# A vision block on one core: the expert biases are turned behind batch 0's QKV products, and each batch's first QKV product begins on high parts

**Profile.** How to read it: one execution, slowest core, us unless ns; L and a number is a source line. 1 busy time by engine, 2 the same in 40 slices (tenths; PEclk the granted TensorE clock), 3 DMA queues, 4 the chain that set the end, 5 groups by cost and what they waited for, 6 DMA issues and landing times.

```text
span 278.2 us, 7906 instructions
## 1 busy us (share of the span) xinstructions
PE 247.2 (89%) x3113; PEld 209.1 (75%) x3113; DVE 184.3 (66%) x416; ACT 124.0 (45%) x226; POOL 63.5 (23%) x81
## 2 busy tenths in 40 slices
PE   3897389999999999999999999949778969989995
PEld 3897269998788899778799778737556769986663
DVE  4556134677937767955787865785979826666664
ACT  2541323455346354516435434544257925554331
POOL 8602300213620131531112441152232100000000
PEclk9999569999999999999999999968999999999999
DMA  6803635692023882004830803660999900001222
GB/s 205 303 7 104 210 131 136 135 265 78 2 48 103 131 247 75 0 2 99 166 35 0 297 5 75 154 75 4 179 194 189 333 16 5 2 2 58 78 79 93
DMA packets 35863, 30.07 MB, mean 108 GB/s; under 512 B 21216, under 2 KB 31744, under 8 KB 35840
## 3 DMA queue, kind: packets, MB, share of 16 engines
q1 hardware_dynamic: 35840, 29.74, 42.7%
HBM read 23.34 MB, written 4.33 MB: 99 GB/s over the span
## 4 chain that ended last, share of the span: by engine, by line
PE 72%; SPq 10%; DVE 9%; issue 5%; ACT 2%; POOL 1%; DMA 1%; DVEq 0%; ACTq 0%
PE bank L366 26%; PE bank L356 17%; PE bank L442 6%; PE bank L638 5%; PE bank L424 5%; SPq L291 4%; PE bank L670 3%; PE bank L455 3%; PE bank L619 3%; DVE xn L898 2%; DVE xnT_low L873 2%; DVE perm_bd L1115 1%; PE bank L587 1%; PE bank L588 1%; SPq L302 1%
## 5 line engine op out<-in xcount | busy, mean ns | idle before, releaser
L1197 POOL TENSOR_TENSOR score<-score,row_max 128x512 f32<-128x512 f32 x16 | 16.8, 1049 | 77.0 <-DVE row_max L927 77.0
L873 DVE TENSOR_TENSOR xT_low<-bank,xT_high 128x512 fp32r<-128x512 f32 x32 | 20.6, 686 | 14.9 <-ACT xT_high L710 14.9
L710 ACT CAST xT_high<-bank 128x512 fp32r<-128x512 f32 x32 | 17.5, 593 | 16.2 <-PE bank L356 16.1
L838 ACT COPY dispT<-bank 128x512 f32 (+1 forms) x32 | 16.9, 590 | 9.7 <-PE bank L588 9.7
L442 PE MATMUL bank<-v_bd,probT 128*32 128x128 f32 x512 | 18.3, 286 | 1.5 <-issue 1.5
L455 PE MATMUL bank<-w_proj,attT 128*128 128x256 f32 x64 | 16.8, 385 | 1.0 <-DVE h L953 1.0
L356 PE MATMUL bank<-ident,x_sb 128*128 128x128 f32 x128 | 17.5, 277 | 0.0
L442 PEld LDWEIGHTS bank<-v_bd,probT 128*32 128x32 f32 x512 | 13.8, 114 | 4.7 <-issue 4.2
L731 ACT COPY h<-bank 128x256 f32<-128x256 f32 x16 | 6.0, 373 | 25.0 <-DVE stat L883 25.0
L1156 DVE COPY mixed<-bank 128x512 f32<-128x512 f32 x16 | 11.1, 692 | 8.3 <-PE bank L356 8.3
L1204 POOL TENSOR_TENSOR att<-att,row_inv 128x256 f32<-128x256 f32 x16 | 9.9, 621 | 28.9 <-DVE att L937 28.9
(11 more groups left out here) (131 smaller groups left out, 609.7 us busy)
## 6 DMA issues: line engine op xcount, KB each, us to landing
x_sb<-x SPq DMA_DIRECT2D x16, 512.0 KB, 4.8
f_sb<-L_ffn_f SPq DMA_DIRECT2D x16, 256.0 KB, 10.4
v_bd<-v_scratch SPq DMA_DIRECT2D x16, 240.0 KB, 4.0
k_bd<-kT SPq DMA_DIRECT2D x16, 128.0 KB, 2.4
v_scratch<-v_sb SPq DMA_DIRECT2D x4, 512.0 KB, 3.2
f_early<-L_ffn_f SPq DMA_DIRECT2D x4, 512.0 KB, 5.5
f_late<-L_ffn_f SPq DMA_DIRECT2D x4, 512.0 KB, 7.0
out<-y_sb SPq DMA_DIRECT2D x16, 128.0 KB, 1.7
```

Of the source, the lines that this page charges most:

```text
L710: nc.scalar.copy(dst, bank[i][:, :]).then_inc(high_done[i] if done is None else done, 1)
L838: nc.scalar.copy(dispT[:, half, :, groups], bank[k].rearrange("p (c e) -> p e c", c=4)).then_inc(copied[k], 1)
L873: nc.vector.tensor_tensor(dst, bank[i][:, :], high_part.bitcast(F32), ALU.subtract).then_inc(copied[i], 1)
L1197: nc.gpsimd.tensor_tensor(rows, rows, row_max[:, t, :].unsqueeze(2).broadcast_to([P, 16, KEYS]), ALU.subtract).then_inc(shifted, 1)
```

**Old kernel.**

| | before |
|---|---|
| median of 3 runs (us) | 279.62 (279.11 to 281.07) |
| profiled execution: its time / span (us) | 280.02 / 278.2 |
| mean granted TensorE clock | 0.969 |
| PE busy | 247.2 us (89%) |
| VectorE busy | 184.3 us (66%) |
| ScalarE busy | 124.0 us (45%) |
| GpSimd busy | 63.5 us (23%) |
| chain that ended last: PE / SyncE's queue / VectorE / issue | 72% / 10% / 9% / 5% |

**Task.**

```python
h = einsum('bhid,oi,od->bho', x, weighted_sum, weight)     # x: 4 x 512 x 256 x 4
h = h + attention(layernorm(h))       # 16 heads of 16, each query sees 13 neighbours, rpb added
h = h + experts(layernorm(h))         # per group of 32 tokens each expert slot takes its best token

# attention: qkv = x @ qkv_w.T + qkv_b; softmax(q*SCALE @ k_window + rpb) @ v_window; @ proj_w.T + proj_b
# the sequence for attention is 512 long here, 4 batches
# experts:
logits = einsum('bgtd,des->bgtes', grouped, controller) + tie
perm = (logits == max(logits, over t))
inner = relu(einsum('bgesd,desf->bgesf', dispatched, f1) + bias)
out = einsum('bgesd,bgtes->bgtd', einsum('bgesf,esfd->bgesd', inner, f2), perm)
```

**Modification.** The transpose of the expert bias moves from ahead of batch 0's `xn` to behind the four wide QKV products, and ScalarE's copy of it moves behind the queries; the job numbers of bank 0 follow. The transfer of the q and k biases counts on a semaphore of its own, `qk_bias_loaded`; keys and the constants of the queries wait for that one, and `vec_loaded` (v bias, projection bias, ties) is waited for at 64 instead of 80, by VectorE just ahead of the value rows. `wide_first` replaces `wide(2)` in batch 0 and in each pass of the loop: it issues the products of the high parts of `xnT` first (with the high and then with the low weights), waits for `xnT_low` half by half, and then issues the two products that read it. The number of products is the same.

```diff
         x_loaded = [sem(f"x_loaded{i}") for i in range(TILES)]
         ident_zero, ident_ready, masks_ready = sem("ident_zero"), sem("ident_ready"), sem("masks_ready")
         tok_w_loaded, qkv_w_loaded, vec_loaded = sem("tok_w_loaded"), sem("qkv_w_loaded"), sem("vec_loaded")
+        qk_bias_loaded = sem("qk_bias_loaded")
         proj_w_loaded, f_bias_loaded, ctl_loaded = sem("proj_w_loaded"), sem("f_bias_loaded"), sem("ctl_loaded")
         proj_turned, early_added, early_rstd = sem("proj_turned"), sem("early_added"), sem("early_rstd")
         w_mixed, q_consts = sem("w_mixed"), sem("q_consts")
...
                         sp.dma_start(dst, src).then_inc(tab_loaded, 16)
                         runs += 1
                     q += n
-            sp.dma_start(qkv_bc[:, :], qkv_b.rearrange("(r p) -> p r", p=P)[:, 0:4]).then_inc(vec_loaded, 16)
+            sp.dma_start(qkv_bc[:, :], qkv_b.rearrange("(r p) -> p r", p=P)[:, 0:4]).then_inc(qk_bias_loaded, 16)
             sp.dma_start(ctl_sb[:, :, :], controller.rearrange("(k p) e s -> p k (e s)", p=P)).then_inc(ctl_loaded, 16)
             sp.wait_ge(tab_loaded, 16 * (1 + runs))
             for quad in range(4):
...
                 for i in range(2):
                     turn4(i, PREP[i] + j01, [rows[:, first + t, i * P:(i + 1) * P] for t in range(TILES)])
 
-            def wide(r, j01, jw):
-                if r == 2:
-                    for i in range(2):
-                        pe.wait_ge(copied[i], PREP[i] + j01 + 1)
+            def wide_first(r, rows_high, jobs, jw):
+
+                room(4 + r, jw)
+                cols = slice(r * P, (r + 1) * P)
+                for k in range(2):
+                    pe.wait_ge(high_done[k], rows_high)
+                    nc.tensor.matmul(bank[4 + r][:, :], w_qkv_high[:, k, cols], xnT_high[:, k, :], start=(k == 0), stop=False)
+                for k in range(2):
+                    nc.tensor.matmul(bank[4 + r][:, :], w_qkv_low[:, k, cols], xnT_high[:, k, :], start=False, stop=False)
+                for k in range(2):
+                    pe.wait_ge(copied[k], jobs[k])
+                    last = nc.tensor.matmul(bank[4 + r][:, :], w_qkv_high[:, k, cols], xnT_low[:, k, :], start=False, stop=(k == 1))
+                last.then_inc(filled[4 + r], 1)
+
+            def wide(r, jw):
                 room(4 + r, jw)
                 products(bank[4 + r][:, :], [(w_qkv_high[:, k, r * P:(r + 1) * P], w_qkv_low[:, k, r * P:(r + 1) * P],
                                               xnT_high[:, k, :], xnT_low[:, k, :]) for k in range(2)]).then_inc(filled[4 + r], 1)
...
                 turn_qkv_weights(n)
             pe.wait_ge(proj_turned, 2)
             turn4(7, 1, [proj_turn[:, o, a * P:(a + 1) * P] for a in range(2) for o in range(2)])
-            pe.wait_ge(f_bias_loaded, 64)
-            turn4(0, PREP[0] + 3, [f_bias_sb[0:32, :]])
             for t in range(TILES):
                 pe.wait_ge(xn_ready, t + 1)
                 for i in range(2):
                     if t == 0:
-                        room(i, PREP[i] + 4)
+                        room(i, X0[i] + 4)
                     last = nc.tensor.transpose(bank[i][:, t * P:(t + 1) * P], xn[:, t, i * P:(i + 1) * P], ident[:, :])
                     if t == TILES - 1:
                         last.then_inc(filled[i], 1)
-            for r in (2, 3, 0, 1):
-                wide(r, 4, WIDE0)
+            wide_first(2, HIGH0[0] + 5, after(X0, 5), WIDE0)
+            for r in (3, 0, 1):
+                wide(r, WIDE0)
+            pe.wait_ge(f_bias_loaded, 64)
+            turn4(0, X0[0] + 5, [f_bias_sb[0:32, :]])
             for t in range(TILES):
                 value_rows(t, 2, 2)
             scores(0, WIDE0 + 1, (0, 1, 2))
...
                 turn_xn(b + 1, ja + 2, xn_ready)
                 turn_att(b, 2, j2a)
                 out_proj(1, j2a, j3a)
-                wide(2, ja + 2, jw + 1)
+                wide_first(2, high_in(b) + 5, after(PREP, ja + 3), jw + 1)
                 turn_att(b, 3, j2a)
                 out_proj(2, j2a, j3a)
-                wide(3, ja + 2, jw + 1)
+                wide(3, jw + 1)
                 out_proj(3, j2a, j3a)
-                wide(0, ja + 2, jw + 1)
-                wide(1, ja + 2, jw + 1)
+                wide(0, jw + 1)
+                wide(1, jw + 1)
                 for t in range(TILES):
                     value_rows(t, j2 + 6, j3 + 6)
                 turn_xn(b, ja + 3, xn2_ready)
...
             for n in (1, 0, 2):
                 act.wait_ge(filled[QKV_BANK[n]], 2)
                 weights_qkv(bank[QKV_BANK[n]], [w_qkv_high], n, lambda dst, src: nc.scalar.copy(dst[0], src)).then_inc(qkv_high_done, 1)
-                if n == 1:
-                    take(0, PREP[0] + 3, f_biasT[:, :], bank[0][:, 0:32])
             take(7, 1, flat(w_proj[:, :, :]), bank[7][:, :])
-            take_xn(4)
+            for i in range(2):
+                high(i, X0[i] + 4, xnT_high[:, i, :])
             act.wait_ge(ctl_loaded, 16)
             nc.scalar.copy(ctl_high[:, :, :], ctl_sb[:, :, :]).then_inc(ctl_high_done, 1)
-            act.wait_ge(vec_loaded, 80)
+            act.wait_ge(qk_bias_loaded, 16)
             keys(0, 0, WIDE0, True)
             keys(0, 1, WIDE0, True)
             act.wait_ge(q_consts, 3)
             queries(0, WIDE0)
             queries(1, WIDE0)
+            take(0, X0[0] + 5, f_biasT[:, :], bank[0][:, 0:32])
             with act.Fori(0, 3) as b:
                 j01, j2, j3, jw = jobs_in(b)
                 ja = j01 + 4
...
             qkv_weights(2)
             dve.wait_ge(masks_ready, 2)
             nc.vector.tensor_tensor(pair_half[:, :], quarter[:, 0:2], quarter[:, 2:4], ALU.add).then_inc(halves_ready, 1)
-            dve.wait_ge(vec_loaded, 80)
+            dve.wait_ge(qk_bias_loaded, 16)
             nc.vector.tensor_scalar(q_scale[:, :], parity[:, :], HD ** -0.5, None, ALU.mult).then_inc(q_consts, 1)
             dve.wait_ge(q_consts, 1)
             for half in range(2):
                 nc.vector.tensor_scalar(q_bias[:, half, :], q_scale[:, :], qkv_bc[:, half:half + 1], None, ALU.mult).then_inc(q_consts, 1)
             dve.wait_ge(ctl_high_done, 1)
             nc.vector.tensor_tensor(ctl_low[:, :, :], ctl_sb[:, :, :], ctl_high[:, :, :].bitcast(F32), ALU.subtract).then_inc(ctl_split, 1)
+            dve.wait_ge(vec_loaded, 64)
             for t in range(TILES):
                 value_rows(t, 2, 2)
             dve.wait_ge(tab_spread, 96)
...
             nc.gpsimd.tensor_tensor(rstd[:, 0:3], var_eps[:, 0:3], minus_half[:, 0:3], ALU.pow).then_inc(early_rstd, 1)
             pool.wait_ge(eps_added, 1)
             nc.gpsimd.tensor_tensor(rstd[:, 3:4], var_eps[:, 3:4], minus_half[:, 3:4], ALU.pow).then_inc(rstd_ready, 1)
-            pool.wait_ge(vec_loaded, 80)
+            pool.wait_ge(vec_loaded, 64)
             pool.wait_ge(xn_ready, TILES)
             add_bias(0)
             with pool.Fori(0, 3) as b:
```

**Outcome.** Change in run time: -2.8%.

The changed kernel takes 273.8 us in the median (270.87 to 275.89, four runs) against 280.0 us for the kernel before. The longest of the four counts as a slow run, and the ratio, which compares fast runs alone, leaves it out: it is 0.9722, with a 95% interval of 0.9674 to 0.977. Measured once more beside the experiments the kernel took 273.64 us against 280.08, a ratio of 0.9772 (0.9695 to 0.985). So it is faster, by 2.3 to 2.8% by the ratios and by 6.2 and 6.4 us between the medians. The forecast was 270.1 us, in a range of 267.5 to 274.0; the first median lies 0.2 us inside its upper end.

A forecast was written before the change was run, and what follows sets the result against it. Up to the first scores the kernel was taken to be bound by TensorE's order of work. Gains of 7.2 us in batch 0 and 2.4 us in the loop, 9.6 us together, gave 270.1 us, range 267.5 to 274.0.

The forecast's parts named there:

- Start of the products: Batch 0: first QKV product at about 28.7 us, 7.2 us earlier, mostly at full clock; value rows done near 37.5.
- Landing of the keys: Batch 0, ahead of the scores: spread keys start near 33 us behind batch 1's x and land near 38.8.
- way to a slower end: Batch 0: keys and x delay each other past the scores' old start, clock halves; some 283 us, chance 0.01 (slower by over 1%).
- the 7.2 us counted for batch 0: Batch 0: scores start about 7.2 us earlier, and the TensorE stages behind them shift whole.
- The loop: Each of three passes: four high-part products run ahead of the second low part, saving 0.8 us a pass, 2.4 in all.

**Why the forecast held, and why it counted some 3 us of gain too much.**

**Main cause.** The kernel became faster (273.8 us against 280.0) because TensorE no longer stands idle for the transfer of the expert bias ahead of batch 0's rows, 5.11 us with a slow clock behind it, and because each pass of the loop no longer waits for the low parts ahead of its first product. Each part was run alone. With only the bias moved the kernel took 275.54 us, a ratio of 0.984 to the kernel before; with only the high parts first it took 276.61 us, a ratio of 0.989. The two gains, 1.6 and 1.1%, each with an interval of 0.9% either way, add up to 2.7%, and the whole change measured 2.3 and 2.8%.

**How near it came.** The range held by 0.2 us, and that is in part luck: 9.6 us of gain were counted, 6.2 and 6.4 were measured, and one step of the sum failed.

**Start of the products: right.** The prediction had batch 0's first QKV product at 28.7 us and the value rows done near 37.5. The trace has 28.00 and 37.29. The expert bias was turned behind the products without anybody waiting for it, and the clock, 0.50 of full speed there before, was 1.00.

**Landing of the keys: forecast 2.2 and 3.4 us too early.** This is the step that failed. The prediction saw that the scores would now wait for the transfers that spread the keys, issued near 33 us behind batch 1's loads of x, and let them land near 38.8. They were issued at 32.63 and 32.31, and the scores could start at 41.02 in one trace and 42.17 in the other. No working is given for the 38.8. In the kernel before, where x was issued 0.6 us later than in the first of these traces, its last piece moved until 37.13. Behind that, 38.8 leaves the keys 1.7 us, little more than the 1.4 us that their 0.5 MB would take at the rate of x (383 GB/s between 31.4 and 36.0 us). But the keys by themselves move for 2.8 us. While they moved alone in the kernel before, the DMA engines had a share of 0.94 and moved 198 GB/s, about half the rate of x (the line gives stretch, length, busy time by engine, clock, DMA share and GB/s):

```profile
42.50:45.00 2.50, 2.50 (x20) 2.40 (x19) 0.82 (x2) 2.15 (x4) 0.00 (x0) 1.00 0.94 198
```

Behind x they began to move 4.2 and 4.3 us after their first issue, against 1.3 alone, and then moved for 3.3 and 4.8 us. x itself was done later than in the kernel before, at 37.46 and 39.41. Counted from the last issue they landed after 6.3 and 7.3 us, against 2.4 alone.

One run shows that x ahead of them held them. With the four keys' transfers issued ahead of x, nothing else altered, they landed within 2.5 us, the scores started at 37.93 right behind the value rows, and the kernel took 271.23 us. Whether the write of the value rows (512 KB, issued at 37.8 us, 3.1 us behind the keys' last issue) slowed them as well stays open. With that write held until the keys had landed, the scores started at 38.73, but x had been issued 1.3 us earlier there and was done 2.0 us earlier; and with the high parts first in the loop alone the keys moved for 4.5 us before any write began.

The Trainium skill, "DMA: Bandwidth & Descriptors", section "Queues, rings and completion order", says that on each DMA engine the descriptors of one issuing engine's ring are consumed in ring order. The first trace fits this: over all engines together the keys' first piece started at 36.86 us, 0.6 us before the last piece of x ended. In the second a few pieces of x still moved beside the keys, until 39.41; the packets do not say on which engine, so the order on each engine is not shown.

The chain of waits in both traces leads from the scores back through SyncE's queue alone: the keys, two loads of tables, x, and before them the four transfers of the expert bias, issued from 26.58 and 26.36 us. The change moved the use of the bias and left its transfers ahead of x and the keys. To issue them later was not tried.

**Clock behind the new wait: not in the sum.** In the two traces of the changed kernel TensorE was idle for 3.74 and 4.89 us ahead of the scores, and their products, 2.83 us at full clock, then took 4.49 and 4.26 us, most of that time with the clock at 0.50. With waits of 1.30, 1.56 and 1.85 us, in three of the altered kernels, the clock stayed at 1.00. The prediction had named the fall of the clock in that wait only as its way to a slower end. It happened, but the wait ended 5.0 and 3.8 us ahead of the old start of the scores. So the 7.2 us counted for batch 0 became 3.3 and 2.4 us at the turn of x behind the scores (48.81 before; 45.52 and 46.43 after).

The Trainium skill, "TensorE: Matmul & The Clock Gate", section "HAM oscillation — how this bites in real kernels", describes a TensorE that waits for DMA between bursts, loses its clock in the wait and starts the next burst slowly. This trace agrees, with the 4.49 us for the scores.

The medians lost less than these traces. Both traced executions had a mean granted clock of 0.981, and so had two of the six others of the changed kernel; the remaining four had 0.985 to 0.987, as have the traces of the altered kernels with the bias moved, in which the scores run at full clock (0.987 and 0.988). The spans of these four were on average 3 us shorter. That the clock fell in this wait in only half of the executions is likely by these numbers, but not shown, as the others left no trace.

**The loop: right, a little more than counted.** The prediction counted 0.8 us a pass, 2.4 us in all. The three passes went from 127.51 to 124.74 us, 0.92 us each, and to 124.76 or 124.77 in the other kernels traced with high parts first, but for the one with the keys ahead of x, where a stop of 0.66 us in the first pass took that much back. The passes end behind the second layer norm, so nothing of the gain was given back there.

**High parts first in batch 0: no gain measured beside the moved bias.** The old order in batch 0 with the new one in the loop took 273.42 us, level with the whole change (273.64). In the traces products that ended earlier only waited longer for the keys.

**What stays open.** Behind the loop, the stretch to the end took 101.9 us in the trace before and 102.2 to 104.4 us in the seven others. In the first trace of the changed kernel 2.0 us were lost there. Three stops of TensorE that the profile puts down to issue are 1.1 us of it (2.08, 1.40 and 0.77 us against 1.51, 1.15 and 0.48 before); the stretch at half clock in the last batch is equally long in both traces, 6.8 us. The stretch behind the loop moved by 1.6 us between two traces of the changed kernel, as much as the stages in dispute, so the times alone do not separate the kernels that differ only in when the keys land. Whether the change has a part in what that stretch takes was not tried. Added up from the traces, batch 0 gave 3.3 and 2.4 us, the loop 2.8 and 2.8, and this stretch took 2.0 and 0.3 back, which leaves the 4.1 and 4.8 us between the spans (278.2 before; 274.1 and 273.4 after).

**What to carry to other kernels.**

A wait for a small transfer that is not needed yet can sit at the head of an in-order engine; moving its consumer back cost nothing here, but what the engine then reaches first is the next transfer, and that one has to be priced with what is queued ahead of it and behind it at the new time, not with its landing time of before. Issue the transfer that the critical engine reads next ahead of the bulk load that is needed later: here that alone brought the scores from 41 to 37.9 us. Where a product is a sum of parts that become ready one after the other, start with the part that is ready first; that was worth 0.92 us a pass where TensorE was otherwise the limit, and no measurable gain where a transfer was.

**What the runs showed of the hardware that was not expected.**

The spread of the keys (0.5 MB from SBUF to SBUF in pieces of 2 KB) kept the DMA engines nearly as busy as the load of x and moved about half as much: alone, it had a share of 0.94 and 198 GB/s from 42.5 to 45.0 us of the kernel before (0.94 and 196 GB/s from 34.0 to 36.5 us with the keys ahead of x), where the load of x in pieces of 4 KB had 0.99 and 383 GB/s. Issued right behind that load, the keys took 6.3 to 7.3 us from their last issue to landing, against 2.4 to 2.5 us alone, and in that mixture the engines had a share of 1.01 to 1.03 and moved 262 to 276 GB/s. A transfer's bytes at another transfer's rate were a poor guide to its time here.
